# Attention's small uses of TensorE: sums placed three places ahead of the first spread, reciprocals made in PSUM, two sets kept

## The chip, the cores and the metric

One core of one Trainium2 chip runs the whole program. The metric is device time in microseconds (us), the median of three runs; lower is better. Engines: PE is TensorE, DVE is VectorE, ACT is ScalarE, POOL is GpSimd, SP only issues transfers here.

## The reference, cut to what matters

The model is a chain of six residual blocks on x of 8 x 512 tokens x 256 features, in float32: a mixture of experts (0.5x), attention, the same experts again (0.5x), an RWKV mixer (0.5x), a Mamba block, the mixer again (0.5x). The change lies in the second block alone, and there in the part behind the projections:

```python
sim = jnp.einsum('bhid,bhjd->bhij', q, k)          # 16 heads of 64, 512 queries, 512 keys
sim = jnp.tanh(sim / SOFTCLAMP) * SOFTCLAMP        # SOFTCLAMP = 50
attn = jax.nn.softmax(sim * DIM_HEAD ** (-0.5), axis=-1)
out = jnp.einsum('bhij,bhjd->bhid', attn, v)
out = out.transpose(0, 2, 1, 3).reshape(b, n, HEADS * DIM_HEAD)
return out @ Wo
```

Softmax needs a sum over the keys for each query and head, and a division by it. The kernel divides after the product with v: o = raw * (1 / sum).

## The kernel before, in words

The blocks run one after the other, with a barrier between them. `attention_stage` first makes q, k and v of all heads and stores them to memory; `attend` (lines 949 to 1285) does the rest. It goes over 8 batches (`over_batches`: batch 0 unrolled, batches 1 to 6 in a hardware loop, batch 7 unrolled), and in each over 8 pairs of heads. A pair is one **slot** p of the batch, and a slot has two **halves**. What each engine does in slot p, in its program's order:

- **PE**: scores of key blocks 0 and 1 of pair p (L1220, 12 matmuls), values of the pair before, second half (L1234, 8 matmuls that need its exponentials), then the small use of place (p, 0); scores of key blocks 2 and 3, values of pair p, first half, then the small use of place (p, 1).
- **ACT**: for each half two tanh (L1193) and one exp (L1198), from PSUM into `pr`.
- **POOL**: adds the four key blocks of `pr` into `total` (L1172, L1176), three additions a pair, both inputs in SBUF.
- **DVE** (`batch`, L1124): `turn_q` of the next pair (L1079, L1081, L1083), the use that answers to place (p-1, 1), `keep_raw` of pair p-1 (L1103: product with v from PSUM into `raw`), `turn_k` of the next pair (L1090, L1092, L1094), the use that answers to place (p, 0).
- **SP**: loads of later pairs, and at p = 7 the store of the batch before.

PE's values of (p, 0) wait until `keep_raw` of pair p-1 has freed the PSUM tile `pO`. The scores of a pair wait for its `turn_q` and `turn_k`.

A **small use** is one of 14 per batch, and each takes one of two banks of the PSUM tile `px` in turn. A use on PE waits until DVE has finished the use two before it (`px_free`). The three kinds are: **sums** 0 and 1 (L1247: the key blocks' total of 4 pairs is summed over partitions; DVE then makes the reciprocals of them: L1108 reciprocal into `rec`, L1111 its rounded part into `rec_both`, L1113 the rest, added into `rec_both`); **spread** 0 to 7 (L1251: the reciprocals of one pair are spread over the partitions; DVE multiplies `raw` by them, L1117); **out** 0 to 3 (L1256: product with Wo of 128 tokens; DVE adds it to x, L1122). Spreads 0 to 3 need sums 0, spreads 4 to 7 need sums 1, out 0 needs all eight multiplications.

The order is written out by hand in `later` and `own` (L998 to L1001). In a slot's place stands one use or none; uses in `later` belong to the batch before, and the one in `own` to the slot's own batch. What is left of batch 7 runs behind the loop (`epilogue`).

Of the kernel before, what the change touches and what calls it, by code (L numbers as in the profile page):

```python
# [5 lines left out]
F32 = mybir.dt.float32  # L6
BF16 = mybir.dt.bfloat16
F32R = mybir.dt.float32r
U32 = mybir.dt.uint32
ALU = mybir.AluOpType  # L10
# [3 lines left out]
P = 128  # L14
D = 256
KC = D // P
SEQ = 512
BATCH = 8
# [6 lines left out]
def wait_at(eng, sem, count, ready):  # L25

    if isinstance(count, int):
        eng.wait_ge(sem, count)  # L30
        return
    value = eng.snap(eng.to_reg(count))  # L32
    eng.wait_ge(ready, 1)
    eng.wait_ge(sem, value)
# [914 lines left out]
def attend(nc, const, x_all, out_dram, qkv_dram, wo_dram, gamma_dram):  # L949
# [10 lines left out]
    with ExitStack() as ctx:  # L960
# [10 lines left out]
        total = s.sb("total", [P, PAIRS, 2, SEQ])  # L971
        raw = s.sb("raw", [P, PAIRS, SEQ])
        o = s.sb("o", [P, PAIRS, SEQ])
        rec = s.sb("rec", [P, SEQ])
        rec_both = s.sb("rec_both", [P, SEQ], F32R)
        column = s.sb("column", [P, 2, 32])
        second = s.sb("second", [P, 1])
        spread = s.sb("spread", [P, 4, 2, DH], F32R)
# [15 lines left out]
        def row(p, v):  # L994
            return 32 * (2 * (p % 2) + v) + p // 2 % 2


        later = [((0, 0), "spread", 0), ((0, 1), "spread", 1), ((1, 0), "spread", 2), ((1, 1), "spread", 3),  # L998
                 ((2, 0), "sums", 1), ((3, 0), "spread", 4), ((3, 1), "spread", 5), ((4, 0), "spread", 6), ((4, 1), "spread", 7),
                 ((5, 0), "out", 0), ((5, 1), "out", 1), ((6, 0), "out", 2), ((6, 1), "out", 3)]  # L1000
        own = [((7, 0), "sums", 0)]  # L1001

        def use_at(n, slot, half):

            for k, (place, what, which) in enumerate(later + own):
                if place == (slot, half):
                    if isinstance(n, int) and n == 0:
                        return (what, n, which, k - len(later), (k - len(later)) % 2) if k >= len(later) else None
                    return what, (n if k >= len(later) else n - 1), which, USES * n + (k - len(later)), (k - len(later)) % 2
            return None  # L1010

        def epilogue(step):
            for k, (place, what, which) in enumerate(later):
                step(what, BATCH - 1, which, USES * BATCH + (k - len(later)), (k - len(later)) % 2)

        def over_batches(eng, batch):
            batch(0)
            with eng.Fori(1, BATCH - 1) as n:
                batch(n)
            batch(BATCH - 1)  # L1020
# [4 lines left out]
        with nc.Block() as block:  # L1025

            @block.sync
            def _(sp):
                def load_qk(n, p):
                    for c in range(4):  # L1030
                        rows = slice(32 * c, 32 * c + 32)
                        sp.dma_start(qk[rows, p % 4].rearrange("i a (b j) -> i (a b) j", j=32),
                                     qkv_dram[bass.ds(n, 1), p, 0:2, :, rows].rearrange("n a (b i) j -> i (n a b) j", i=32)
                                     ).then_inc(qk_landed[p % 4], 16)

                def load_v(n, p):
                    sp.dma_start(vs[:, p % 4], qkv_dram[bass.ds(n, 1), p, 2].rearrange("n (t p) d -> p (n t) d", p=P)
                                 ).then_inc(v_landed[p % 4], 16)

                def store(n):  # L1040
                    sp.dma_start(out_dram[bass.ds(n * SEQ, SEQ), :].rearrange("(t p) d -> p t d", p=P),
                                 x_all[:, bass.ds(n, 1)].rearrange("p g t d -> p (g t) d")).then_inc(stored, 16)

                def batch(n):
                    for p in range(PAIRS):
                        m = PAIRS * n + p
                        if not (isinstance(n, int) and n == BATCH - 1 and p >= PAIRS - 4):
                            coming = (n, p + 4) if p < 4 else (n + 1, p - 4)
                            wait_at(sp, k_turned, m + 1, ready)
                            load_qk(*coming)  # L1050
                            wait_at(sp, pv_ready, m + 3, ready)
                            load_v(*coming)
                        if p == 7 and not (isinstance(n, int) and n == 0):
                            wait_at(sp, px_free, USES * n + 2, ready)
                            store(n - 1)

                load_qk(0, 0)
                sp.dma_start(gamma[:], gamma_dram).then_inc(landed, 16)
                load_v(0, 0)
                for p in range(1, 4):  # L1060
                    load_qk(0, p)
                    load_v(0, p)
                sp.dma_start(wo[:], wo_dram).then_inc(wo_landed, 16)
                over_batches(sp, batch)
                sp.wait_ge(px_free, USES * BATCH + 2)
                store(BATCH - 1)
                sp.wait_ge(stored, 16 * BATCH)

            @block.vector
            def _(dve):  # L1070
# [26 lines left out]
                def keep_raw(n, p):  # L1097
                    m = PAIRS * n + p
                    wait_at(dve, pv_ready, m + 3, ready)
                    if not (isinstance(n, int) and n == 0):  # L1100

                        wait_at(dve, divided, m + (1 - PAIRS), ready)
                    dve.tensor_copy(raw[:, p, :], pO[:]).then_inc(raw_kept, 1)  # L1103

                def use(what, n, which, number, bank):
                    wait_at(dve, px_psum, number + 1, ready)
                    if what == "sums":
                        dve.reciprocal(rec[:], px[:, bank, :]).then_inc(rec_made, 1)  # L1108
                        wait_at(dve, rec_made, 2 * n + which + 1, ready)
                        dve.sem_inc(px_free, 1)  # L1110
                        dve.tensor_copy(rec_both[:], rec[:]).then_inc(rec_rounded, 1)  # L1111
                        wait_at(dve, rec_rounded, 2 * n + which + 1, ready)
                        dve.scalar_tensor_tensor(out=rec_both[:], in0=rec_both[:].bitcast(F32), scalar=second[:, 0:1], in1=rec[:],  # L1113
                                                 op0=ALU.mult, op1=ALU.add).then_inc(rec_ready, 1)
                    elif what == "spread":
                        wait_at(dve, raw_kept, PAIRS * n + which + 1, ready)
                        dve.tensor_tensor(o[:, which, :], raw[:, which, :], px[:, bank, :], ALU.mult).then_inc(divided, 1)  # L1117
                        wait_at(dve, divided, PAIRS * n + which + 1, ready)
                        dve.sem_inc(px_free, 1)
                    else:  # L1120
                        x = x_all[:, bass.ds(n, 1), which, :].rearrange("p g d -> p (g d)")
                        dve.tensor_tensor(x, x, px[:, bank, 0:D], ALU.add).then_inc(px_free, 1)  # L1122
# [35 lines left out]
                dve.tensor_scalar(second[:], second[:], -1.0, None, ALU.mult).then_inc(setup, 1)  # L1158
                dve.wait_ge(setup, 4)
                over_batches(dve, batch)  # L1160
                keep_raw(BATCH - 1, PAIRS - 1)
                epilogue(use)

# [50 lines left out]
            def _(pe):  # L1214
# [22 lines left out]
                        last.then_inc(pv_ready, 1)  # L1237

                def use(what, n, which, number, bank):
                    wait_at(pe, px_free, number + 1, ready)  # L1240
                    if what == "sums":
                        wait_at(pe, added, 3 * PAIRS * n + (12 * which + 18), ready)
                        for c in range(2):
                            for p in range(4 * which + 2 * c, 4 * which + 2 * c + 2):
                                for v in range(2):
                                    rows = slice(row(p, v) // 32 * 32, row(p, v) // 32 * 32 + 32)
                                    last = pe.matmul(px[rows, bank, :], column[:, c, :], total[:, p, v, :], start=(c == 0), stop=(c == 1),  # L1247
                                                     skip_group_check=True)
                    elif what == "spread":
                        wait_at(pe, rec_ready, 2 * n + (which // 4 + 1), ready)  # L1250
                        last = pe.matmul(px[:, bank, :], spread[:, which % 4].rearrange("p v d -> p (v d)"), rec_both[:], start=True, stop=True)  # L1251
                    else:
                        wait_at(pe, divided, PAIRS * n + PAIRS, ready)
                        tokens = slice(which * P, (which + 1) * P)
                        for p in range(PAIRS):
                            last = pe.matmul(px[:, bank, 0:D], o[:, p, tokens], wo[:, p, :], start=(p == 0), stop=(p == PAIRS - 1))  # L1256
                    last.then_inc(px_psum, 1)
# [1023 lines left out]
```

## Time and profile before

| what | us |
|---|---|
| median of 3 runs (lowest, highest) | 2664.59 (2662.28, 2668.45) |
| the profiled execution's own time | 2664.69 |
| its span in the trace | 2663.0 |
| `attend`, first score matmul to last addition to x | 775.1 to 1448.6 |
| PE busy over the whole span | 2119.7 (80%) |
| DVE busy over the whole span | 1616.1 (61%) |
| ACT, POOL busy over the whole span | 1189.0 (45%), 1154.3 (43%) |

All times in the rows are of one profiled execution. The span runs from its first to its last instruction, and 1.7 us of the execution's time lie outside it. "Busy" is time in which an engine works on an instruction; a PE matmul's end is modelled, and neighbours overlap by some 0.07 us, so that the distance from start to start is the better measure of what one takes.

### The profile page before, as it was taken

The page shows a single profiled execution, that of the slowest core. Times are in us where ns is not written, and L with a number is a line of the kernel's source. Part 1 is how long each engine was busy: PE and PEld are TensorE (multiplying, and loading weights), DVE is VectorE, ACT ScalarE, POOL GpSimd, SP SyncE. Part 2 cuts the span into 40 slices and gives each one's busy share as a digit, 9 for nine tenths or more (in the row PEclk, how much of TensorE's full clock was granted, in tenths as well). Part 3 has the DMA queues.
Part 4 walks back from the last instruction along what each step waited for, and adds up shares of the span by engine and source line. Part 5 has one row for each costly group of instructions (what it writes and reads, how often), then busy time and mean ns, then how long its engine had stood idle before and what let it go on. Part 6 is the DMA issues. An engine that isn't in the chain of part 4 may idle for free. (4 is left out here: it accounts for less than half of the span.)

```text
span 2663.0 us, 50589 instructions
## 1 busy us (share of the span) xinstructions
PE 2119.7 (80%) x14924; PEld 1484.3 (56%) x14924; DVE 1616.1 (61%) x2431; ACT 1189.0 (45%) x1396; POOL 1154.3 (43%) x712
## 2 busy tenths in 40 slices
PE   4079994999949999999996329996779943999968
PEld 1069993777824444444544129995555522666646
DVE  4933333676647667766674863333764577666667
ACT  2012222666649777776781102221224423666622
POOL 2025442777838667666672014442001121444400
PEclk9579996999979999999998759998889975999989
DMA  4949953666665434444430819983211100000001
GB/s 148 345 147 300 300 145 110 189 193 197 190 153 101 80 72 90 90 79 79 76 67 26 311 61 293 301 261 74 79 37 48 56 24 24 28 28 32 24 28 48
DMA packets 513027, 328.36 MB, mean 123 GB/s; under 512 B 278817, under 2 KB 479905, under 8 KB 500257
## 3 DMA queue, kind: packets, MB, share of 16 engines
q1 hardware_dynamic: 494496, 301.95, 38.8%
q0 software_dynamic: 18432, 25.18, 5.0%
q8 instruction: 53, 0.87, 0.1%
q14 instruction: 46, 0.37, 0.0%
HBM read 230.60 MB, written 100.66 MB: 124 GB/s over the span
## 5 line engine op out<-in xcount | busy, mean ns | idle before, releaser
L1176 POOL TENSOR_TENSOR attn_total<-attn_total,attn_pr 128x1024 f32<-128x1024 f32 x128 | 309.5, 2418 | 146.1 <-ACT attn_pr L1198 137.5
L1193 ACT ACTIVATE attn_pr<-attn_pS 128x1024 f32<-128x1024 f32 x256 | 247.6, 1019 | 173.1 <-PE attn_pS L1220 172.4
L1234 PE MATMUL attn_pO<-attn_pr,attn_vs 128*64 128x512 f32 x1024 | 248.0, 604 | 18.2 <-DVE attn_raw L1103 10.4
L1198 ACT ACTIVATE attn_pr<-attn_pr 128x2048 f32<-128x2048 f32 x128 | 244.9, 1913 | 9.8
L869 POOL TENSOR_TENSOR heads_rn<-heads_ss,const_minus_half 128x16 f32<-128x16 f32 x64 | 208.1, 3264 | 77.2 <-DVE heads_ss L825 76.4
L631 PE MATMUL moe_b_pH<-moe_b_xgT,moe_b_w 128*128 128x128 f32 x1536 | 186.2, 281 | 0.0
L631 PE MATMUL moe_a_pH<-moe_a_xgT,moe_a_w 128*128 128x128 f32 x1536 | 185.0, 280 | 0.0
L631 PEld LDWEIGHTS moe_b_pH<-moe_b_xgT,moe_b_w 128*128 128x128 f32 x1536 | 177.4, 194 | 7.9 <-issue 7.9
L631 PEld LDWEIGHTS moe_a_pH<-moe_a_xgT,moe_a_w 128*128 128x128 f32 x1536 | 176.2, 193 | 7.9 <-issue 7.9
L1172 POOL TENSOR_TENSOR attn_total<-attn_pr 128x1024 f32<-128x1024 f32 x64 | 152.0, 2376 | 60.6 <-ACT attn_pr L1198 60.0
L938 PE MATMUL heads_pc<-heads_w,heads_xT 128*128 128x512 f32 x384 | 153.3, 399 | 8.7 <-DVE heads_xT_lo L818 8.7
L702 DVE TENSOR_TENSOR moe_b_hb<-moe_b_pH,moe_b_b 128x1024 f32<-128x1024 f32 x48 | 58.8, 1225 | 164.1 <-PE moe_b_pH L631 164.1
L702 DVE TENSOR_TENSOR moe_a_hb<-moe_a_pH,moe_a_b 128x1024 f32<-128x1024 f32 x48 | 58.8, 1225 | 163.1 <-PE moe_a_pH L631 163.1
L938 PE MATMUL heads_pc<-heads_w,heads_xT_lo 128*128 128x512 f32 x384 | 153.7, 400 | 0.0
L938 PE MATMUL heads_pc<-heads_w_lo,heads_xT 128*128 128x512 f32 x384 | 153.1, 399 | 0.0
L882 ACT ACTIVATE heads_qkv<-heads_pc 128x512 f32<-128x512 f32 x192 | 113.5, 591 | 84.8 <-PE heads_pc L938 84.7
L1220 PE MATMUL attn_pS<-attn_qT,attn_kT 64*128 64x512 f32 x512 | 116.0, 446 | 35.1 <-DMA attn_wo<-in_wo 33.7
L1234 PEld LDWEIGHTS attn_pO<-attn_pr,attn_vs 128*64 128x64 f32 x1024 | 65.3, 136 | 138.3 <-issue 123.1
L829 DVE TENSOR_TENSOR heads_qkv<-heads_qkv,heads_rn 128x1024 f32<-128x1024 f32 x64 | 78.4, 1225 | 75.2 <-POOL heads_rn L869 75.2
L1256 PE MATMUL attn_px<-attn_wo,attn_o 128*128 128x256 f32 x512 | 120.7, 391 | 3.0 <-DVE attn_o L1117 2.0
L1962 POOL TENSOR_TENSOR mamba_scan_xw<-mamba_xs,mamba_weight 128x512 f32 x32 | 33.5, 1048 | 198.0 <-PE mamba_scan_p_y L2085 158.5
L1256 PEld LDWEIGHTS attn_px<-attn_wo,attn_o 128*128 128x128 f32 x512 | 96.9, 194 | 38.7 <-issue 24.9
(415 smaller groups left out, 4796.2 us busy)
## 6 DMA issues: line engine op xcount, KB each, us to landing
moe_a_w<-in_w SPq DMA_DIRECT2D x48, 1024.0 KB, 6.1
qkv<-heads_qkv SPq DMA_DIRECT2D x96, 512.0 KB, 3.3
moe_b_w<-in_w SPq DMA_DIRECT2D x48, 1024.0 KB, 6.1
attn_qk<-qkv SPq DMA_DIRECT2D x256, 128.0 KB, 3.1
attn_vs<-qkv SPq DMA_DIRECT2D x64, 256.0 KB, 2.9
moe_a_w<-in_w SPq DMA_DIRECT2D x48, 256.0 KB, 8.8
moe_b_w<-in_w SPq DMA_DIRECT2D x48, 256.0 KB, 8.4
all_x<-x SPq DMA_DIRECT2D x16, 512.0 KB, 6.3
```

The source lines that it names most:

```text
L631: last = pe.matmul(pH[:, v, j, :], w1[:, u, c, j * P:(j + 1) * P], xgT[:, v, c, :], start=(c == 0), stop=(c == KC - 1))
L702: dve.tensor_tensor(hb[:, u % 2], pH[:, u % 2], bias, ALU.add).then_inc(h_biased, 1)
L869: pool.tensor_tensor(rn[:, t, a], ss[:, t, a], const.minus_half[:, 0:HEADS], ALU.pow).then_inc(rn_ready, 1)
L882: act.activation(qkv[:, t, j // 2, heads, :], pc[:, j, :].rearrange("p (h d) -> p h d", d=DH), ACT.Copy).then_inc(chunk_kept, 1)
L938: last = pe.matmul(pc[:, j, :], x[:, c, tokens], by[:, c, columns], start=(c == 0 and m == 0), stop=(c == KC - 1 and m == 2))
L1172: pool.tensor_tensor(total[:, p], pr[:, b, :, 0, :], pr[:, b, :, 1, :], ALU.add).then_inc(added, 1)
L1176: pool.tensor_tensor(total[:, p], total[:, p], pr[:, b, :, j, :], ALU.add).then_inc(added, 1)
L1193: act.activation(pr[:, p % 2, :, j, :], pS[:, j % 2], ACT.Tanh).then_inc(tanh_ready, 1)
L1198: act.activation(keys, keys, ACT.Exp, scale=CLAMP * DH ** -0.5).then_inc(exp_ready, 1)
L1220: last = pe.matmul(pS[:, j % 2, v, :], keys[rows, p % 2, j * P:(j + 1) * P], queries[rows, p % 2, :], start=(k == 0), stop=(k == 2))
L1234: last = pe.matmul(pO[rows, :], vs[:, p % 4, j, rows], pr[:, p % 2, v, j, :], start=(j == 0), stop=(j == GT - 1))
L1256: last = pe.matmul(px[:, bank, 0:D], o[:, p, tokens], wo[:, p, :], start=(p == 0), stop=(p == PAIRS - 1))
```

## The change

The edit does four things, all in `attend`.

1. The two lists become one, `order`, whose last field says whether a use belongs to the batch before (1) or to the slot's own (0). Sums 0 goes from place (7, 0) to (6, 0), and spread 0 from (0, 0) of the next batch to (7, 1) of its own; sums 1 goes from (2, 0) to (1, 0); the other spreads and out 0 to out 2 move by one or two places. Out 3 stays at (6, 1). Empty places were (2, 1) and (7, 1), and are (2, 0) and (7, 0).
2. The reciprocal is written over the sums in `px`, and its rounded part and the rest read it there; the SBUF tile `rec` is gone.
3. `rec_both` has two sets, one for sums 0 and one for sums 1.
4. DVE frees the bank (`px_free`) behind the last of the three instructions and a wait for it, no longer behind the first. Where a place of the order has nothing to do (batch 0, and sums 0 in the epilogue) a use "none" only moves the two counters on. The counts that SP waits for before a store are raised to fit.

```diff
-        rec = s.sb("rec", [P, SEQ])
-        rec_both = s.sb("rec_both", [P, SEQ], F32R)
+        rec_both = s.sb("rec_both", [P, 2, SEQ], F32R)
...
-        later = [((0, 0), "spread", 0), ((0, 1), "spread", 1), ((1, 0), "spread", 2), ((1, 1), "spread", 3),
-                 ((2, 0), "sums", 1), ((3, 0), "spread", 4), ((3, 1), "spread", 5), ((4, 0), "spread", 6), ((4, 1), "spread", 7),
-                 ((5, 0), "out", 0), ((5, 1), "out", 1), ((6, 0), "out", 2), ((6, 1), "out", 3)]
-        own = [((7, 0), "sums", 0)]
+        order = [((0, 0), "spread", 1, 1), ((0, 1), "spread", 2, 1), ((1, 0), "sums", 1, 1), ((1, 1), "spread", 3, 1),
+                 ((2, 1), "spread", 4, 1), ((3, 0), "spread", 5, 1), ((3, 1), "spread", 6, 1), ((4, 0), "spread", 7, 1),
+                 ((4, 1), "out", 0, 1), ((5, 0), "out", 1, 1), ((5, 1), "out", 2, 1), ((6, 0), "sums", 0, 0),
+                 ((6, 1), "out", 3, 1), ((7, 1), "spread", 0, 0)]
+        FIRST_USE = 11
...
-            for k, (place, what, which) in enumerate(later):
-                step(what, BATCH - 1, which, USES * BATCH + (k - len(later)), (k - len(later)) % 2)
+            for k, (place, what, which, old) in enumerate(order[:FIRST_USE + 2]):
+                step(what if old else "none", BATCH - 1, which, USES * BATCH + (k - FIRST_USE), (k - FIRST_USE) % 2)
...
                     wait_at(dve, px_psum, number + 1, ready)
-                    if what == "sums":
-                        dve.reciprocal(rec[:], px[:, bank, :]).then_inc(rec_made, 1)
+                    if what == "none":
+                        dve.wait_ge(px_free, number + 2)
+                        dve.sem_inc(px_free, 1)
+                    elif what == "sums":
+                        rec, both = px[:, bank, :], rec_both[:, which, :]
+                        dve.reciprocal(rec, rec).then_inc(rec_made, 1)
                         wait_at(dve, rec_made, 2 * n + which + 1, ready)
+                        dve.tensor_copy(both, rec).then_inc(rec_rounded, 1)
+                        wait_at(dve, rec_rounded, 2 * n + which + 1, ready)
+                        dve.scalar_tensor_tensor(out=both, in0=both.bitcast(F32), scalar=second[:, 0:1], in1=rec,
+                                                 op0=ALU.mult, op1=ALU.add).then_inc(rec_ready, 1)
+                        wait_at(dve, rec_ready, 2 * n + which + 1, ready)
                         dve.sem_inc(px_free, 1)
-                        dve.tensor_copy(rec_both[:], rec[:]).then_inc(rec_rounded, 1)
-                        wait_at(dve, rec_rounded, 2 * n + which + 1, ready)
-                        dve.scalar_tensor_tensor(out=rec_both[:], in0=rec_both[:].bitcast(F32), scalar=second[:, 0:1], in1=rec[:],
-                                                 op0=ALU.mult, op1=ALU.add).then_inc(rec_ready, 1)
...
                 over_batches(dve, batch)
+                use(*use_at(BATCH - 1, PAIRS - 1, 1))
                 keep_raw(BATCH - 1, PAIRS - 1)
                 epilogue(use)
...
                 def use(what, n, which, number, bank):
+                    if what == "none":
+                        pe.wait_ge(px_psum, number)
+                        pe.sem_inc(px_psum, 1)
+                        return
...
-                        last = pe.matmul(px[:, bank, :], spread[:, which % 4].rearrange("p v d -> p (v d)"), rec_both[:], start=True, stop=True)
+                        last = pe.matmul(px[:, bank, :], spread[:, which % 4].rearrange("p v d -> p (v d)"), rec_both[:, which // 4, :], start=True, stop=True)
```

## Rows read from the trace of the kernel before

**Rows 1.** Busy time by stretch, each from one sums 0 to the next.
```profile
core 0: us, PE busy (x) PEld busy (x) DVE busy (x) ACT busy (x) POOL busy (x), PEclk, DMA share, GB/s
833.29:913.95 80.66, 77.62 (x426) 39.48 (x424) 56.69 (x74) 61.48 (x49) 60.53 (x26) 1.00 0.43 79
...
996.92:1079.91 82.99, 77.80 (x426) 39.80 (x424) 58.47 (x74) 61.30 (x49) 57.54 (x24) 1.00 0.43 82
...
1328.88:1408.31 79.43, 77.28 (x426) 39.01 (x425) 54.34 (x71) 61.07 (x49) 57.65 (x24) 1.00 0.32 67
```

**Rows 2.** Who waited for whom, 996.92 to 1079.91: us, times, longest.
```profile
PE attn_px L1251 <- DVE attn_rec_both L1113: 2.8, 2, 1.5
...
PE attn_pO L1234 <- DVE attn_raw L1103: 1.7, 2, 0.9
```

**Rows 3.** PE in order of time behind sums 0: start, us, what, [idle before].
```profile
1079.91 1.92 PE L1247 MATMUL attn_px<-attn_total,attn_column 128*32 128x512 f32 x16
1081.77 0.51 PE L1220 MATMUL attn_pS<-attn_qT,attn_kT 64*128 64x512 f32 x2
...
1083.37 1.94 PE L1234 MATMUL attn_pO<-attn_pr,attn_vs 128*64 128x512 f32 x8
...
1090.17 0.47 PE L1251 MATMUL attn_px<-attn_rec_both,attn_spread 128*128 128x512 f32 x1 [1.31 <-DVE attn_rec_both L1113]
...
1093.12 1.94 PE L1234 MATMUL attn_pO<-attn_pr,attn_vs 128*64 128x512 f32 x8 [0.88 <-DVE attn_raw L1103]
```

**Rows 4.** PE in order of time behind sums 1.
```profile
1023.90 1.92 PE L1247 MATMUL attn_px<-attn_total,attn_column 128*32 128x512 f32 x16
...
1034.35 0.47 PE L1251 MATMUL attn_px<-attn_rec_both,attn_spread 128*128 128x512 f32 x1 [1.49 <-DVE attn_rec_both L1113]
...
1037.29 1.94 PE L1234 MATMUL attn_pO<-attn_pr,attn_vs 128*64 128x512 f32 x8 [0.87 <-DVE attn_raw L1103]
...
1051.51 3.69 PE L1256 MATMUL attn_px<-attn_wo,attn_o 128*128 128x256 f32 x16 [0.34 <-DVE attn_o L1117]
```

**Rows 5.** DVE in order of time behind sums 1.
```profile
1024.69 0.69 DVE L1103 COPY attn_raw<-attn_pO 128x512 f32<-128x512 f32 x1 [0.49 <-DVE attn_o L1117]
...
1027.52 3.35 DVE L1108 RECIPROCAL attn_rec<-attn_px 128x512 f32<-128x512 f32 x1
...
1031.55 2.65 DVE L1113 SCALAR_TENSOR_TENSOR attn_rec_both<-attn_rec_both,attn_second,attn_rec 128x512 fp32r<-128x512 f32 x1
...
1036.47 0.68 DVE L1103 COPY attn_raw<-attn_pO 128x512 f32<-128x512 f32 x1
...
1040.63 0.73 DVE L1079 STREAM_TRANSPOSE attn_flat<-attn_qk 128x512 f32<-128x512 f32 x1 [0.67 <-issue]
...
1048.33 0.73 DVE L1079 STREAM_TRANSPOSE attn_flat<-attn_qk 128x512 f32<-128x512 f32 x1 [0.67 <-issue]
```

**Rows 6.** Groups of instructions, 996.92 to 1079.91: busy us, mean ns | idle before.
```profile
L1083 DVE SCALAR_TENSOR_TENSOR attn_qT_lo<-attn_flat,attn_scale,attn_qT 128x512 fp32r<-128x512 f32 x8 | 6.0, 751 | 0.8
...
L1092 DVE CAST attn_kT<-attn_flat 128x512 fp32r<-128x512 f32 x8 | 5.5, 692 | 0.8
...
L1113 DVE SCALAR_TENSOR_TENSOR attn_rec_both<-attn_rec_both,attn_second,attn_rec 128x512 fp32r<-128x512 f32 x2 | 5.5, 2760 | 0.2
...
L1117 DVE TENSOR_TENSOR attn_o<-attn_raw,attn_px 128x512 f32<-128x512 f32 x8 | 5.4, 678 | 0.0
...
L1111 DVE CAST attn_rec_both<-attn_rec 128x512 fp32r<-128x512 f32 x2 | 0.9, 427 | 0.3
```

**Rows 7.** DVE and POOL in order of time in batch 7.
```profile
1362.26 0.75 DVE L1113 SCALAR_TENSOR_TENSOR attn_rec_both<-attn_rec_both,attn_second,attn_rec 128x512 fp32r<-128x512 f32 x1
...
1362.31 5.41 POOL L1176 TENSOR_TENSOR attn_total<-attn_total,attn_pr 128x1024 f32<-128x1024 f32 x2 [2.00 <-ACT attn_pr L1198]
```

**Rows 8.** PE and POOL in order of time in the epilogue.
```profile
1415.13 4.80 POOL L1176 TENSOR_TENSOR attn_total<-attn_total,attn_pr 128x1024 f32<-128x1024 f32 x2 [2.84 <-ACT attn_pr L1198]
...
1427.18 1.19 PE L1251 MATMUL attn_px<-attn_rec_both,attn_spread 128*128 128x512 f32 x2 [4.94 <-DVE attn_rec_both L1113]
```

More of the change, by code:

```diff
@@ L995, in row @@
             return 32 * (2 * (p % 2) + v) + p // 2 % 2
-        later = [((0, 0), "spread", 0), ((0, 1), "spread", 1), ((1, 0), "spread", 2), ((1, 1), "spread", 3),
-                 ((2, 0), "sums", 1), ((3, 0), "spread", 4), ((3, 1), "spread", 5), ((4, 0), "spread", 6), ((4, 1), "spread", 7),
-                 ((5, 0), "out", 0), ((5, 1), "out", 1), ((6, 0), "out", 2), ((6, 1), "out", 3)]
-        own = [((7, 0), "sums", 0)]
+        order = [((0, 0), "spread", 1, 1), ((0, 1), "spread", 2, 1), ((1, 0), "sums", 1, 1), ((1, 1), "spread", 3, 1),
[3 more added lines that the diff above has]
+        FIRST_USE = 11
         def use_at(n, slot, half):
-            for k, (place, what, which) in enumerate(later + own):
+            for k, (place, what, which, old) in enumerate(order):
                 if place == (slot, half):
-                    if isinstance(n, int) and n == 0:
-                        return (what, n, which, k - len(later), (k - len(later)) % 2) if k >= len(later) else None
-                    return what, (n if k >= len(later) else n - 1), which, USES * n + (k - len(later)), (k - len(later)) % 2
+                    number = USES * n + (k - FIRST_USE)
+                    if isinstance(n, int) and n == 0 and old:
+                        return ("none", n, which, number, (k - FIRST_USE) % 2) if k > FIRST_USE else None
+                    return what, (n - 1 if old else n), which, number, (k - FIRST_USE) % 2
             return None
         def epilogue(step):
-            for k, (place, what, which) in enumerate(later):
-                step(what, BATCH - 1, which, USES * BATCH + (k - len(later)), (k - len(later)) % 2)
+            for k, (place, what, which, old) in enumerate(order[:FIRST_USE + 2]):
+                step(what if old else "none", BATCH - 1, which, USES * BATCH + (k - FIRST_USE), (k - FIRST_USE) % 2)
         def over_batches(eng, batch):
@@ L1053, in batch @@
                         if p == 7 and not (isinstance(n, int) and n == 0):
-                            wait_at(sp, px_free, USES * n + 2, ready)
+                            wait_at(sp, px_free, USES * n + 4, ready)
                             store(n - 1)
@@ L1064, in _ @@
                 over_batches(sp, batch)
-                sp.wait_ge(px_free, USES * BATCH + 2)
+                sp.wait_ge(px_free, USES * BATCH + 4)
                 store(BATCH - 1)
```

## The prediction

> **What bounds the kernel now.** I read the busy time by stretch first. `attend` is periodic: from the sums 0 of one batch to that of the next it takes 82.99 us, and in these PE is busy for 77.80, ACT for 61.30, DVE for 58.47, POOL for 57.54, at a granted clock of 1.00 [rows 1]. PE is the bound, and what it does not work are its waits. The list of waits gives them: it waits 2.8 us in two times for the reciprocals' last instruction (L1113) and 1.7 us in two times for `keep_raw` (L1103) [rows 2].
>
> The order of time shows where. From row to row, sums take PE 1.86 us (1079.91 to 1081.77), the scores of half a slot 1.60 (to 1083.37; I use 1.59) [rows 3]. The other steps: values 1.87 (1.94 less the overlap of 0.07), a spread 0.43, an out 3.65, which together give an out half of 7.1. Back to back, sums, scores, values, scores, values, spread, scores are 10.80 us to the next values. Behind sums 0 these values start 13.21 us later (1079.91 to 1093.12), so 2.4 us are lost, most of it in front of spread 0 (1.31) and of the values (0.88) [rows 3]. Behind sums 1 they start after 13.39 us (1023.90 to 1037.29), 2.6 lost, by waits of 1.49 and 0.87 [rows 4]. To out 0 it is 27.61 us where back to back is 24.34 (10.80 and 13.54 for four values, three spreads and three scores more): 3.27 lost in all behind sums 1, with 0.34 in front of out 0 as the last of it [rows 4]. Behind sums 0 the same count is 2.65 with the small gaps. So a batch is 77.1 us of PE steps (2 x 24.34 and 4 x 7.1) and 5.9 of waits. The stretch before the unrolled batch 7's end confirms the floor: it took 79.43 us [rows 1], with 2.3 of waits behind sums 0 and none behind sums 1.
>
> The cause of the waits is DVE's order. Behind sums 1 it has to do `keep_raw` and `turn_k`, then the reciprocal (3.35), its rounded part (0.43) and the rest (2.65), 1027.52 to 1034.20; then `turn_q`, and only then `keep_raw` at 1036.47, which PE's values wait for [rows 5].
>
> **Part by part. The three DVE instructions.** L1113 took 2760 ns, twice a batch; it reads `rec_both` and `rec` in SBUF. L1083 is the same operation on the same shape with one input in PSUM, and takes 751 [rows 6]. In batch 7 L1113 itself took 0.75, where it started 0.05 us ahead of POOL's addition, and POOL's pair of additions then took 5.41 [rows 7] against 4.80 for such a pair alone [rows 8]. So some 2 us of the 2.76 are a wait for POOL, which has both inputs in SBUF too. With `rec` in PSUM I take 0.75 (bounds 0.68, as L1117 with SBUF and PSUM inputs, and 2.87, if the wait for POOL stays). The Trainium skill says this as a rule (SBUF — State Buffer, Who interferes with whom): a DVE instruction with two SBUF inputs contends with a GpSimd instruction that reads SBUF, one with a single SBUF input outside the 2-port modes does not. By that rule, the trace agrees: 751 against 2760 ns.
>
> The rounded part (L1111) reads SBUF at 427 ns; from PSUM I take 0.69, as L1092 does this very cast at 692 [rows 6] (bounds 0.43 and 0.75). Cost 0.26. The reciprocal reads PSUM already and now also writes it. No row has a DVE instruction with both ends in PSUM. I take 3.35 unchanged (bounds 3.35 and, if write and read took turns, 6.7), since at 3.35 it is far longer than any copy of that shape and so not bound by moving data.
>
> The added wait behind L1113 is like the one behind each L1117 (wait for its own end, free the bank), and behind that one `turn_q` starts 0.67 us later [rows 5], where today it starts at once. Cost 0.74 (bounds 0, 0.75). What is queued behind it on DVE is `turn_q` and then everything that PE waits for. Nobody waits for the bank itself: the use two places on is a spread that needs the reciprocals anyway.
>
> **Sums 0 at (6, 0).** I lay out DVE from the start of sums 0 = 0. `keep_raw` starts at 0.39, `turn_k` ends at 3.3, reciprocal 3.23 to 6.58, cast 6.71 to 7.40, rest 7.51 to 8.26, gap, `turn_q` 8.92 to 11.28, addition of out 3 to 11.7, `keep_raw` of pair 6 at 12.8 (when its values are done) to 13.5. PE: sums to 1.86, scores, values to 5.32, out 3 to 8.97, scores, values to 12.43, scores to 14.02. Its values of (7, 0) need 13.5 and start on time; spread 0 at 15.9 finds the reciprocals ready since 8.3. Out 3, 3.65 us of PE, now lies between sums 0 and its spread and covers the chain with over 1.5 us to spare. Of 2.65 us lost, 0.1 stays (a plain half has 3.46 us of PE, and ACT needs 61.30 / 16 = 3.83 a half [rows 1]).
>
> **Sums 1 at (1, 0).** DVE is less late here, so the reciprocal starts at 3.23 and not at 3.62. Then as above to the end of `turn_q` at 11.28. But now a use stands in (1, 1): spread 3's multiplication (0.68, to 11.96) and the wait behind it (0.49, as at 1024.69) come ahead of `keep_raw` of pair 1, which is 12.45 to 13.14. PE's values of (2, 0) start at 13.28; back to back they would at 10.80. So 2.48 us are lost here, where today's 2.6 are: what L1113 gives (1.9) goes to the cast, the wait and the multiplication. Spread 4 itself no longer waits. From there DVE (7.70 us for a slot with two spreads, 1040.63 to 1048.33 [rows 5]) is just ahead of PE (2 x 3.89 and ACT's pace): `keep_raw` of pairs 2 and 3 is in time, and spread 7's multiplication ends 0.14 us late for out 0. With 0.1 for ACT, 2.7 us are lost instead of 3.27.
>
> POOL's sums of pair 7 end some 5 us ahead of sums 1, SP's stores wait for the same out 3 at the same place, and the second set of `rec_both` keeps the reciprocals of sums 1 from overwriting what spread 3 still reads. These three cost and give nothing; without the second set sums 1 would have to wait for spread 3.
>
> A period thus becomes 77.1 + 0.1 + 2.7 = 79.9 us, 3.05 less.
>
> **The ends.** The five periods between sums 0 of batches 1 and 6: 5 x 3.05 = 15.3. The first (80.66 us [rows 1]) already has a short L1113 and little wait: 0.8. In the last, 79.43, sums 0's 2.3 of waits go but unrolled batch 7's sums 1, today without a wait, gets 1.15 (unrolled gaps are shorter): 1.05 less. The epilogue gets longer. Sums 0 now delays the last scores by 1.86, of which today's wait for the last exponential hid 1.4: +0.5. Sums 1 comes two spreads earlier, but POOL's last addition ends at 1419.93 [rows 8] and holds it: only -0.3. PE stands 4.94 us for the reciprocals today [rows 8]; the cast adds 0.26, and spread 3's multiplication is now behind them: +0.5 together. Out 3 takes out 2's bank, since the empty use lies between, and waits for its addition (0.42 and two signals): +0.65. Together +1.3.
>
> Sum: -15.3 - 0.8 - 1.05 + 1.3 = -15.9 against the profiled execution's 2664.7, of which the runs' median (2664.59) is no different: 2648.8. All stages behind start after a barrier and move as they are.
>
> **The rivals.**
> (a) The wait behind L1113 costs nothing, because DVE's following waits run beside it. Then sums 1 loses 1.74 instead of 2.48: 0.74 x 6 = 4.4 less, 2644.4. For it: today's gap behind L1113 is none. Against it: every L1117 shows 0.49 or 0.67. Chance 0.14.
> (b) L1113 still waits for POOL, as one input stays in SBUF. Its 2.1 us more make 0.6 of loss at sums 0 and 4.6 at sums 1, a period of 82.6: 2662. Against it stand L1083 and L1117, each with an input in SBUF and never slow. Chance 0.05.
> (c) Slower: a reciprocal from PSUM into PSUM takes twice as long. At 6.7 us the chain behind sums 0 is 1.9 too late even for out 3's cover, sums 1 loses 5.8, and a period is 85.1: +2.2 x 5, and +3 at the ends: 2679. The gain is used up when the chain grows by 2.3 us: sums 1 pays all of it, sums 0 what is beyond 1.6. For it speaks only that no row shows the form; against it that the instruction is not bound by moving data. Chance 0.04.
> The Trainium skill has a rule against the move to PSUM (VectorE: DVE Perf Modes, Why PSUM operands drop a tier): fp32 with a PSUM operand runs at single rate. The trace agrees for the copy, 427 against 692 ns, and it would leave the 3.35 us as they are, since their source is in PSUM today.
>
> **How the numbers follow.** Main case 0.75 (2648.8, its own range 2645 to 2653, for a loss of 1.8 to 3.1 us at sums 1), (a) 0.14, (b) 0.05, (c) 0.04, something else 0.02. The range 2643 to 2655 holds the main case and (a). About 0.2%, or 5.3 us, is what a measurement of this kernel can tell from no change. Faster by more: main case and (a), and a little of the rest, 0.91; within it: (b), 0.05; slower 0.04.
>
> **What would show it.** Right: L1113 at 0.75 in all 16; no wait of PE's spreads on it inside the batches; one wait a batch on L1103, in front of the values of (2, 0), of 2 to 2.5 us; periods of 79.9; a wait in front of out 3 in the epilogue. Wrong: L1108 longer than 3.4, L1113 over 1 us, a second wait on L1103 behind sums 0, waits in front of out 0 over 0.5, or a granted clock below 1.00 in the periods.

## The result, and the profile after

The change brings 0.17%: 2657.57 us (median of 20 runs, 2652.02 to 2663.60) against 2662.43 (20 runs, 2657.28 to 2669.87), ratio 0.9983 with a 95% interval of 0.9975 to 0.9990. That is 4.9 us, under a third of the 15.9 forecast and outside the range, though on the side that was forecast.

The traces put it where it was made. From the first score matmul to the last addition to x, `attend` took 673.5 us before and 669.0 after (775.04 to 1444.00), 4.5 less. The profiled execution itself, at 2652.0, is the lowest of the 20: the stages behind `attend` took another 8 us less in it than in the one before. Nothing in the change reaches them, and the medians don't show it. So I compare `attend` and its periods, and not spans. The periods repeat from batch to batch within some 0.1 us.

Busy time by stretch of the changed kernel, each stretch again from one sums 0 to the next, the last from sums 0 of batch 7 to the end of `attend`:

```profile
core 0: us, PE busy (x) PEld busy (x) DVE busy (x) ACT busy (x) POOL busy (x), PEclk, DMA share, GB/s
825.64:902.63 76.99, 73.91 (x411) 36.60 (x409) 54.83 (x73) 61.37 (x49) 59.73 (x26) 1.00 0.44 83
902.63:984.49 81.86, 78.95 (x427) 39.51 (x425) 55.24 (x74) 61.18 (x49) 56.80 (x24) 0.98 0.44 83
984.49:1066.41 81.92, 79.03 (x427) 39.53 (x425) 55.24 (x74) 61.19 (x49) 56.83 (x24) 0.98 0.44 83
1312.15:1390.83 78.68, 77.21 (x427) 38.97 (x425) 55.23 (x74) 61.22 (x49) 56.92 (x24) 1.00 0.36 71
1390.83:1444.00 53.17, 42.70 (x190) 25.05 (x188) 21.11 (x25) 12.94 (x10) 14.23 (x6) 0.84 0.03 10
```

A period is 81.92 us, where [rows 1] have 82.99 and the forecast 79.9. DVE has 3.2 us less to do. But PE, which does the same matmuls, is busy for 79.03 us and not for 77.80, and its clock column says 0.98 where it said 1.00. (The stretches at the ends don't compare with [rows 1] one to one: sums 0 stands two halves earlier, so the first has one out less, 411 matmuls against 426, and the last, which here holds the epilogue too, one more.)

PE's waits in the period 984.49 to 1066.41 (total us, times, longest), against [rows 2]:

```profile
PE attn_pO L1243 <- DVE attn_raw L1106: 2.4, 1, 2.4
...
PE attn_pO L1243 <- issue: 0.4, 1, 0.4
```

One long wait is left of the four, the one forecast in front of the values of (2, 0), and 0.4 us of a kind that was not forecast. The groups of the same period, for [rows 6]:

```profile
L1243 PE MATMUL attn_pO<-attn_pr,attn_vs 128*64 128x512 f32 x130 | 33.1, 629 | 2.9 <-DVE attn_raw L1106 2.4 <-issue 0.4
...
L1115 DVE RECIPROCAL attn_px<-attn_px 128x512 f32<-128x512 f32 x2 | 6.7, 3356 | 0.0
...
L1119 DVE SCALAR_TENSOR_TENSOR attn_rec_both<-attn_rec_both,attn_second,attn_px 128x512 fp32r<-128x512 f32 x2 | 1.5, 746 | 0.2
L1117 DVE CAST attn_rec_both<-attn_px 128x512 fp32r<-128x512 f32 x2 | 1.4, 690 | 0.2
```

The three DVE instructions are as forecast: 746, 690 and 3356 ns. What is new is in the first line: the values' matmuls average 629 ns, and 604 before. In order of time behind sums 1, against [rows 4]:

```profile
1012.67 1.92 PE L1260 MATMUL attn_px<-attn_total,attn_column 128*32 128x512 f32 x16
...
1020.01 1.94 PE L1243 MATMUL attn_pO<-attn_pr,attn_vs 128*64 128x512 f32 x8
...
1025.92 3.48 PE L1243 MATMUL attn_pO<-attn_pr,attn_vs 128*64 128x512 f32 x8 [2.39 <-DVE attn_raw L1106]
1029.33 0.49 PE L1264 MATMUL attn_px<-attn_rec_both,attn_spread 128*128 128x512 f32 x1
```

The values of (2, 0) start 13.25 us after sums 1 (forecast 13.28). But these 8 matmuls take 3.48 us where the same 8 take 1.94 everywhere else. The windows of the wait, of those values and of what follows have the reason in the clock column, the third number from the end:

```profile
1023.53:1025.90 2.37, 0.00 (x1) 0.01 (x1) 1.88 (x4) 2.28 (x3) 2.37 (x2) 0.95 1.02 206
1025.92:1029.33 3.41, 3.41 (x8) 0.83 (x8) 2.77 (x5) 1.34 (x1) 2.90 (x2) 0.54 0.50 78
1029.33:1033.00 3.67, 3.67 (x23) 1.72 (x21) 1.93 (x3) 2.07 (x3) 3.02 (x2) 1.00 0.00 0
```

The granted clock falls near the end of the 2.39 us wait, stands at 0.54 of full over the values (the lower of its two levels, 1.2 GHz, for nearly all of them), and is at 1.00 again behind them. The Trainium skill describes such a gate (TensorE: Matmul & The Clock Gate, Part 1): after idleness it passes only half of the clock's pulses. The trace agrees, with 3.41 us start to start against 1.87.

DVE in order of time in the same place, for [rows 5]:

```profile
1019.35 0.69 DVE L1117 CAST attn_rec_both<-attn_px 128x512 fp32r<-128x512 f32 x1
1020.15 0.75 DVE L1119 SCALAR_TENSOR_TENSOR attn_rec_both<-attn_rec_both,attn_second,attn_px 128x512 fp32r<-128x512 f32 x1
1021.56 0.73 DVE L1082 STREAM_TRANSPOSE attn_flat<-attn_qk 128x512 f32<-128x512 f32 x1 [0.67 <-DVE attn_rec_both L1119]
...
1023.92 0.68 DVE L1125 TENSOR_TENSOR attn_o<-attn_raw,attn_px 128x512 f32<-128x512 f32 x1
1025.08 0.69 DVE L1106 COPY attn_raw<-attn_pO 128x512 f32<-128x512 f32 x1 [0.49 <-DVE attn_o L1125]
```

It holds the two pieces that stretch the wait: 0.67 us behind the added wait, and the multiplication with the 0.49 behind it in front of `keep_raw`.

### The profile page after: what moved, and what is told of

It reads as the page before. It is cut to its first block and busy times, and to the rows that moved or that the text cites. A ratio compares the mean times of both kernels' runs of the same rounds, so it can differ in the third digit from the quotient of the medians.

```text
span 2650.3 us, 50617 instructions
## 1 busy us (share of the span) xinstructions
PE 2128.5 (80%) x14924; PEld 1485.8 (56%) x14924; DVE 1597.3 (60%) x2431; ACT 1188.4 (45%) x1396; POOL 1149.1 (43%) x712
## 5 line engine op out<-in xcount | busy, mean ns | idle before, releaser
L1243 PE MATMUL attn_pO<-attn_pr,attn_vs 128*64 128x512 f32 x1024 | 255.7, 620 | 24.8 <-DVE attn_raw L1106 15.9
```

The source lines that it names most:

```text
L1243: last = pe.matmul(pO[rows, :], vs[:, p % 4, j, rows], pr[:, p % 2, v, j, :], start=(j == 0), stop=(j == GT - 1))
```

## The experiments

All against the kernel before on the same chip; "period" is between sums 0 of two batches inside the loop. "Start to start" is the distance from the start of one step of PE to that of the next.

| kernel | median us | ratio (95%) | period | PE's long waits in a period | `attend` |
|---|---|---|---|---|---|
| before (four sets of runs) | 2662.4 to 2664.4 | 1 | 82.99 | 1.31, 0.87; 1.49, 0.87 | 673.5 |
| changed | 2657.57 | 0.9983 (0.9975 to 0.9990) | 81.92 | 2.39 | 669.0 |
| changed_again | 2658.24 | 0.9981 (0.9970 to 0.9991) | 81.96 | 2.40 | 667.7 |
| split_wait | 2650.39 | 0.9945 (0.9926 to 0.9964) | 80.36 | 1.21, 1.12 | 661.6 |
| psum_old_order | 2655.00 | 0.9967 (0.9955 to 0.9978) | 81.51 | 1.64; 1.52 | 665.3 |
| order_only | 2668.80 | 1.0016 (1.0004 to 1.0028) | 83.17, 84.07 in turn | 3.53 | 679.0 |
| late_mult_no_wait | 2640.11 | 0.9907 (0.9889 to 0.9924) | 79.05 | 0.47 | 650.4 |
| no_added_wait | 2646.65 | 0.9934 (0.9918 to 0.9951) | 79.82 | 1.64 | 657.2 |
| longer_wait_old_order | one run, 2659.88 | | 82.11 | 2.19; 1.54 | 671.1 |
| exp_wait_last | 2635.45 | 0.9894 (0.9878 to 0.9911) | 78.54 | 0.72 | 648.5 |
| psum_old_order_no_wait | 2644.89 | 0.9935 (0.9918 to 0.9952) | 80.11 | 0.92; 0.89 | 656.8 |
| keep_busy | 2654.41 | 0.9962 (0.9947 to 0.9977) | 80.62 | 0.33 | 662.0 |
| longer_wait_twice | one run, 2669.84 | | 82.72 and 83.74 | 0.61, 2.20; 1.17 | 676.3 |

**split_wait.** The same work on DVE, the wait cut in two:

```diff
+                            if p == 2:
+                                keep_raw(n, p - 1)
                             here = use_at(*((n, p - 1, 1) if p else (n - 1, PAIRS - 1, 1)))
                             if here:
                                 use(*here)
-                            keep_raw(*((n, p - 1) if p else (n - 1, PAIRS - 1)))
+                            if p != 2:
+                                keep_raw(*((n, p - 1) if p else (n - 1, PAIRS - 1)))
```

> The changed kernel with one thing moved on VectorE: in slot 2 keep_raw of pair 1 comes ahead of spread 3's multiplication, not behind it. All of DVE's work up to turn_k stays the same. Theory (clock): the 2.4 us wait of PE in front of the values of (2, 0) lets the granted clock fall, and the values then take 3.48 us instead of 1.94. Here the wait is cut in two, about 1.2 us in front of the values and about 1.1 us in front of the next scores (they wait for turn_k), with the same sum; both are shorter than the 1.49 us that cost no clock in the kernel before. Values of (2, 0) then take 1.94 us and a period goes from 81.92 to 80.3-80.5 us, the whole about 10 us under the changed kernel. Rival (place): the slow values belong to the place behind sums 1 and DVE's work there, not to the length of the wait: 3.48 us stay, period 81.9, time as the changed kernel.

PE in order of time behind sums 1:

```profile
1024.01 1.94 PE L1246 MATMUL attn_pO<-attn_pr,attn_vs 128*64 128x512 f32 x8 [1.21 <-DVE attn_raw L1106]
1025.88 0.49 PE L1267 MATMUL attn_px<-attn_rec_both,attn_spread 128*128 128x512 f32 x1
1027.49 0.50 PE L1232 MATMUL attn_pS<-attn_qT,attn_kT 64*128 64x512 f32 x2 [1.12 <-DVE attn_kT_lo L1097]
```

1.21 and 1.12 make 2.33, hardly less than 2.39 (start to start both kernels lose 2.45), but the values take 1.94 us and the period is 80.36: 1.56 us less for the same waiting. So one long pause costs something beside its own time that two short ones don't, and the place alone costs nothing.

**psum_old_order.** The new reciprocals, two sets and added wait, with the old lists `later` and `own`; the use "none" never occurs.

> The old order of the small uses (sums 0 at (7, 0), sums 1 at (2, 0)) with the new reciprocals: made in PSUM, two sets, bank freed behind the added wait. Theory: L1113's 2.76 us become 0.75, cast 0.69, added wait 0.74. PE loses 1.3 us in front of the values behind sums 0 and 1.7-1.8 behind sums 1, each under the length that costs clock, so a period is 80.2-80.5 us against 82.99 before and 81.92 in the changed kernel; attend some 18 us shorter than before, time about 2645. Rival (the order is what gains): the period is no better than the changed kernel's 81.9.

Waits of 1.64 and 1.52 us, all values of the loop at 1.94, but the period came out at 81.51, 1.0 to 1.3 over the forecast. Start to start these two waits and the one in front of out 0 make 3.7 us (1.71, 1.60, 0.41); with 77.1 that is 80.8. The other 0.7 is spread over six gaps of 0.06 to 0.17 a period, which I had left out. It is still under the changed kernel's 81.92: as it stands, the new order makes the period longer than its own reciprocals alone do. The medians say the same (0.9967 against 0.9983), but their intervals overlap by 0.0003; the periods, and `attend` with 665.3 against 669.0 and 667.7, are the better evidence.

**order_only.** The changed kernel with `rec` back in SBUF:

```diff
-                        rec, both = px[:, bank, :], rec_both[:, which, :]
-                        dve.reciprocal(rec, rec).then_inc(rec_made, 1)
+                        both = rec_both[:, which, :]
+                        dve.reciprocal(rec[:], px[:, bank, :]).then_inc(rec_made, 1)
                         wait_at(dve, rec_made, 2 * n + which + 1, ready)
+                        dve.sem_inc(px_free, 1)
```

> The new order and the two sets, with the old reciprocals through the SBUF tile rec and the bank freed behind the first instruction. Theory (clock): L1113 is held by POOL again (2.7-2.9 us at both sums). Out 3 covers it behind sums 0 (0.5 us lost); behind sums 1 the values of (2, 0) wait 3.4-3.5 us, the clock falls and they take 3.5 us or more: period 82.9-83.3, no better than before. Rival (no clock cost, only the wait): period 81.2, some 10 us under the kernel before.

```profile
1032.29 3.68 PE L1243 MATMUL attn_pO<-attn_pr,attn_vs 128*64 128x512 f32 x8 [3.53 <-DVE attn_raw L1107]
1035.90 0.79 PE L1264 MATMUL attn_px<-attn_rec_both,attn_spread 128*128 128x512 f32 x1
1036.62 0.79 PE L1229 MATMUL attn_pS<-attn_qT,attn_kT 64*128 64x512 f32 x2
```

PE in order of time. A wait of 3.53 us, and now the spread (0.79, else 0.50) and the first scores are slow too. The period was 83.17 us, as forecast, in every other batch, and 84.07 in those between. The order alone (with the second set) is slower than the kernel before, by 0.16%. The instruction that was L1113 took 2.86 to 2.89 us at every sums of the loop again, so the 0.75 of the changed kernel comes from PSUM and not from where it now stands.

**late_mult_no_wait.** Spread 3's multiplication behind `turn_k`, and no wait behind L1119:

```diff
-                            if here:
+                            if here and p != 2:
                                 use(*here)
...
-                        here = use_at(n, p, 0)
+                        here = use_at(n, 1, 1) if p == 2 else use_at(n, p, 0)
...
-                        wait_at(dve, rec_ready, 2 * n + which + 1, ready)
                         dve.sem_inc(px_free, 1)
```

> The changed kernel with spread 3's multiplication moved behind turn_k of slot 2 on VectorE, and without the added wait behind the reciprocals' last instruction (the bank's next writer, a spread, waits for that instruction anyway). Theory: the chain in front of keep_raw of pair 1 is 1.17 + 0.74 us shorter, the wait in front of the values of (2, 0) falls from 2.39 to 0.5-0.6 us, the values take 1.94 us again, and the period is 78.2-78.5 us against 81.92: 3.5 x 6 = 21 us under the changed kernel, 2636 or so, if nothing else becomes late. Rival (DVE only moves its lateness): the late multiplication makes spread 5 or turn_q wait, and a period stays over 80 us.

The wait is 0.47 us and the values 1.94. The period, 79.05, missed the forecast 78.2 to 78.5: it keeps 0.44 at (7, 0), which the changed kernel has too, 0.38 in front of out 0, and small gaps. 2640.1 us beats both kernels.

**no_added_wait.** That last line alone taken out of the changed kernel.

> The changed kernel without the added wait behind the reciprocals' last instruction (the bank is given free at once; its next writer, a spread, waits for that instruction anyway). Theory (clock): the wait in front of the values of (2, 0) falls from 2.39 by 0.74 to 1.65 us, a length that cost no clock in the old order with PSUM reciprocals (1.64), so the values take 1.94 us and a period is 79.6 us against 81.92: the 0.74 of the wait and 1.54 of the clock. Rival (the clock falls at any wait at this place, or already at 1.65 us): the period is 81.2.

1.64 us of waiting, values 1.94, period 79.82 (forecast 79.6). The shorter wait gives 0.74 us and the clock 1.54; 0.2 comes back as a gap behind the next spread, so that 2.10 are left. One wait behind one DVE instruction cost some 11 us of the whole.

**longer_wait_old_order.** A useless transpose ahead of sums 0's reciprocal, in psum_old_order:

```diff
                         rec, both = px[:, bank, :], rec_both[:, which, :]
+                        if which == 0:
+                            dve.transpose(extra[:], wo[:, 0:2, :].rearrange("p a d -> p (a d)"))
```

> The old order with the new reciprocals (period 81.50, PE's waits 1.64 us behind sums 0 and 1.52 behind sums 1), and one more VectorE instruction without use, a 128x512 transpose from SBUF into a tile that nobody reads (0.72 us), ahead of the reciprocal of sums 0 alone. It is there only to make the wait longer. Theory (clock, by length of the wait): behind sums 0 the wait becomes 2.3-2.4 us, and the values there take 3.4-3.5 us; behind sums 1 nothing changes. Period 83.7-83.9. Rival (the slow values belong to the place (2, 0) of the new order): all values 1.94 us, period 82.2-82.3.

The outcome lay between the two. The wait became 2.18 to 2.21 us, less than meant, and only one of five was followed by slow values: windows of those behind 2.21 and of the next batch's behind 2.19.

```profile
934.30:937.60 3.30, 3.30 (x9) 0.86 (x9) 2.44 (x5) 1.20 (x1) 2.87 (x2) 0.55 0.92 145
1017.42:1019.30 1.88, 1.88 (x9) 0.56 (x9) 1.67 (x3) 1.30 (x1) 1.44 (x2) 1.00 1.12 176
```

The rival that only the place (2, 0) is slow falls by that one (old order, behind sums 0, clock 0.55). Its period was 1.1 us longer.

**exp_wait_last.** late_mult_no_wait with the waits of PE's `values` in another order:

```diff
-                    wait_at(pe, exp_ready, 2 * m + (a + 1), ready)
                     if a == 0:
                         wait_at(pe, v_landed[p % 4], 32 * n + (16 * (p // 4) + 16), ready)
                         if not (isinstance(n, int) and m == 0):
                             wait_at(pe, raw_kept, m, ready)
+                    wait_at(pe, exp_ready, 2 * m + (a + 1), ready)
```

> The kernel with the late multiplication and without the added wait (period 79.05), and on PE one order of waits changed: in front of the first half of the values the wait for the exponentials comes last, behind those for v and for keep_raw, which are fulfilled earlier. Theory (queue): the values of (7, 0) start 0.53 us after the exponential's end, while second halves, which have that one wait, start 0.14 us after; the 0.4 is the handling of the two later waits, which have to be worked through after the first is fulfilled. With the order changed the 0.44 us gap at (7, 0) goes, and a period is 78.6. Rival (the 0.44 us is something else, the profile puts it to issue): the gap stays, period 79.05.

ACT and PE of the changed kernel in order of time, the exponential of (7, 0) and the values behind it (it ends at 998.46, they start at 999.00):

```profile
996.55 1.91 ACT L1207 ACTIVATE attn_pr<-attn_pr 128x2048 f32<-128x2048 f32 x1
...
999.00 1.94 PE L1243 MATMUL attn_pO<-attn_pr,attn_vs 128*64 128x512 f32 x8 [0.43 <-issue]
```

The same two in this kernel (995.14 and 995.28):

```profile
993.22 1.92 ACT L1206 ACTIVATE attn_pr<-attn_pr 128x2048 f32<-128x2048 f32 x1
...
995.28 1.94 PE L1242 MATMUL attn_pO<-attn_pr,attn_vs 128*64 128x512 f32 x8
```

0.54 became 0.14, and the period 78.54, as forecast. That the period fits is in part luck: the small gaps at other slots, 0.5 us in sum, went too, while the waits at (2, 0) and in front of out 0 grew from 0.47 and 0.38 to 0.72 and 0.52. 2635.45 us, ratio 0.9894, is the fastest of all.

**psum_old_order_no_wait.** psum_old_order without the added wait.

> The old order with the new reciprocals and without the added wait: both PE waits become 0.74 us shorter (0.9 and 0.8). Theory: period 80.0 (81.50 less 2 x 0.74), attend some 653. Against it stand 79.6 for the new order without the added wait, and 79.05 for the new order with the late multiplication too: so the new order is worth 0.4 to 0.9 us a period once the long wait is gone. Rival (the order is worth nothing): 79.6 or less.

The period is 80.11. With the added wait gone from both, the new order is 0.3 us a period better (79.82), too little for the medians (0.9934, 0.9935), and 1.1 with the late multiplication (79.05). It needs the latter: the empty place (2, 0) helps only if DVE fills it.

**keep_busy.** The changed kernel with useless matmuls in the wait:

```diff
+                        if p == 2 and not (isinstance(n, int) and n == 0):
+                            wait_at(pe, px_free, USES * n - 6, ready)
+                            wait_at(pe, rec_ready, 2 * n, ready)
+                            for _ in range(8):
+                                pe.matmul(px[:, 1, :], spread[:, 0].rearrange("p v d -> p (v d)"), rec_both[:, 1, :], start=True, stop=True)
                         values(n, p, 0)
```

> The changed kernel with eight more matmuls on PE, without use (each the first spread's weights over the second set of reciprocals, into the free bank that spread 4 overwrites afterwards), in the wait in front of the values of (2, 0). PE's queue waits for the reciprocals, not for keep_raw, to start them; they take 8 x 0.22 = 1.8 us of the 2.39. Theory (clock): PE does 48 x 0.22 = 12 us of useless work more in attend, but its longest pause is 0.6-0.7 us, the clock doesn't fall, the values take 1.94 us, and a period goes from 81.92 to 80.4 us: some 9 us faster than the changed kernel. Rival (the slow values come from something other than the pause, such as contention with DVE's keep_raw in PSUM): 3.48 us stay, period 81.9.

```profile
1022.93 2.14 PE L1290 MATMUL attn_px<-attn_rec_both,attn_spread 128*128 128x512 f32 x8
1025.40 1.94 PE L1243 MATMUL attn_pO<-attn_pr,attn_vs 128*64 128x512 f32 x8 [0.33 <-DVE attn_raw L1106]
```

PE does 7 x 8 matmuls more, 2.07 us a batch, and the kernel gets faster: `attend` 662.0 us against 669.0 and 667.7, the median 2654.4 against 2658.2 on the same chip (the intervals of the two ratios overlap by 0.0007), the period 80.62 against 81.92 and 81.96, in every batch. `keep_raw` falls into the same moment, so contention with it is out. It is the pause of PE that costs.

**longer_wait_twice.** As longer_wait_old_order with two transposes.

> As longer_wait_old_order, with two useless transposes (2 x 0.72 us) ahead of the reciprocal of sums 0. There one made the wait behind sums 0 2.19 us, and the values stayed at 1.94 us in most batches, but took 3.31 once, behind a wait of 2.21. Theory (clock, by length of the wait): with two the wait is 2.9 us, and the values behind it take 3.3-3.7 us in every batch, in the old order too; behind sums 1 (1.54) they stay 1.94. Period 84.3-84.6 against 82.1. Rival (only the place (2, 0) of the new order is slow): 1.94 us, period 82.8.

The forecast missed. The second transpose moved the wait rather than lengthened it: spread 0 now waits 0.61 us for the reciprocals, and the values again only 2.20. Two of five were followed by slow values (3.05 us start to start), the others by 1.87. The two kernels show the edge from both sides and no more.

**changed_again.**

> The changed kernel as it is, on the same chip as the two others. Every theory expects its time as before: period 81.9 us, 3.48 us for the values of (2, 0) in batches 1 to 6, 2656-2658 us.

Period 81.96, ratio 0.9981. The slow stretch lay differently: the granted clock was 1.00 over the whole wait of (2, 0) and fell only behind it, the values took 2.96 to 3.12 us, and the spread (0.80) and the first scores behind them were slow as well; the sum was the same to 0.05 us.

All waits of PE on `keep_raw` in the loop, each with the time from the start of the values behind it to the next PE step (1.87 is full clock):

| wait, us | kernels | behind it |
|---|---|---|
| 0.28 to 1.89 | all kernels that have such a wait | 1.86 or 1.87, all |
| 2.17 to 2.21 | longer_wait_old_order, longer_wait_twice | 1.86 or 1.87 seven times, 3.04 to 3.23 three times |
| 2.36 to 2.41 | changed, changed_again | 2.89 to 3.42; 1.87 in the first batch of each |
| 3.5 | order_only | 3.48 to 3.62, all |

A second place shows how little the length alone tells here. In front of the very first values of `attend`, in batch 0, PE waits for ACT's exponential. In nine traces this pause was 2.17 to 2.30 us: behind it the values took 1.86 or 1.87 us in three (before, keep_busy, no_added_wait) and 3.19 to 3.57 in six. A pause of 2.26 us, the same to 0.01, was followed by either. There the granted clock had come up from 0.50 only shortly before the pause (in the kernel before 0.50 over 775.91 to 777.91, 0.98 over the 2.2 us behind), so the cases are not of one kind with those in the loop. But between 2.1 and 2.4 us the length alone does not decide, and each `attend` above holds up to 1.7 us of this chance.

## Why the prediction was wrong

**The step that failed** is "So 2.48 us are lost here" under sums 1. The wait was right (2.39 in the profile's count, 2.45 start to start against 2.48), its price was not. I took a wait of PE for its own length. In the kernel before, the loss of 2.6 us behind sums 1 was two pauses, 1.49 and 0.87 [rows 4]; in the changed kernel the same loss is one pause, and behind it PE runs at half clock for some 3 us, 1.54 us more. I compared only the sums, 2.48 against 2.6, and called it even. The rows that should have warned me were there. PEclk 1.00 in each of [rows 1] is a clock with no pause over 1.5 us. And the epilogue had the price: behind the pause of 4.94 us two spreads took 1.19 us [rows 8], where two take 0.74 ahead of it. PE in order of time, and the window behind the pause, both of the kernel before:

```profile
1416.97 0.74 PE L1251 MATMUL attn_px<-attn_rec_both,attn_spread 128*128 128x512 f32 x2
...
1427.18:1431.50 4.32, 2.78 (x4) 1.05 (x4) 2.75 (x4) 0.00 (x0) 0.00 (x0) 0.50 0.00 0
```

The prediction uses the wait of [rows 8], but neither the 1.19 beside it nor the clock of 0.50. I named a clock below 1.00 as a sign that the prediction is wrong, but gave it neither a mechanism nor a chance; it should have been a rival, as the loop held no pause of 2.4 us and so no price for one. split_wait, keep_busy and no_added_wait show it from three sides. Five batches at 1.54 us are 7.7 us: without them the median would be some 2650, inside the range, and split_wait measured 2650.4.

**The sum.** Of the 11.4 us between forecast (15.9) and `attend` (4.5), 5 x 1.98 lie in the five periods: 1.54 each for the clock, 0.4 at (7, 0) (0.5 where the forecast has 0.1), and small gaps of some 0.2, less 0.14 that out 0 no longer waits. The other 1.4 lie in the ends.

**Sums 0.** "Out 3 covers it" held: PE waits for DVE nowhere between sums 0 and sums 1. But "0.1 stays" was mis-sized: the values of (7, 0) lose 0.5. I had taken the exponential's end plus 0.14 as their start, from second halves; a first half has two waits more behind it in PE's queue, and started 0.54 later. exp_wait_last shows that it is this.

**The DVE instructions.** 0.75 in all 16 (forecast 0.75), cast 0.69 (0.69), reciprocal 3.36 (3.35), gap behind the added wait 0.67 (0.66 to 0.74). Rivals (a), (b) and (c) all fell: the gap was there, POOL never held L1119, and a reciprocal from PSUM into PSUM takes no longer.

**Behind sums 1.** Spread 4 didn't wait, `keep_raw` of pairs 2 and 3 was in time, out 0 did not wait at all (forecast 0.14).

**The ends.** Forecast 0.55 us less, measured 0.9 more (4.54 less in `attend`, of which 5.41 are the five periods). The epilogue has the clock again: behind a wait of 2.36 us for POOL's last addition the sums took 2.48 us and not 1.92, and the spread 0.80 and not 0.50. (In changed_again, behind 2.35, they took 1.92 and 0.50.) Slow spreads and outs behind the wait for the reciprocals are in both kernels. How the 0.9 divides over the ends was not measured. The wait in front of out 3 was there, with 0.52:

```profile
1413.55 2.48 PE L1260 MATMUL attn_px<-attn_total,attn_column 128*32 128x512 f32 x16 [2.36 <-POOL attn_total L1185]
1415.96 0.80 PE L1264 MATMUL attn_px<-attn_rec_both,attn_spread 128*128 128x512 f32 x1
...
1439.82 3.72 PE L1269 MATMUL attn_px<-attn_wo,attn_o 128*128 128x256 f32 x16 [0.52 <-DVEq L1112]
```

**What stays open.** Why pauses of 2.2 us, alike to 0.01, are now followed by the lower clock and now not, and why the first batch of the loop escapes it at 2.36 and 2.37, no run here tells. The 0.7 us of small gaps in psum_old_order's period were not taken apart; exp_wait_last had only one of this size, so the order of waits may be behind part of them.

## What to carry to other kernels

Where PE is the bound, don't add up its waits: look how long each single one is, and give a pause that is longer than any in the loop a case of its own, with slow matmuls behind it. Its price may stand elsewhere in the same trace, as it did here in the epilogue: look behind the long pauses at the ends. Two pauses of 1.2 us were 1.6 us a batch cheaper than one of 2.4, and useless matmuls in the pause paid for themselves.

When work is moved so that a chain is covered, lay out what stands in front of the next thing that PE needs on the other engine. Here the new order covered sums 0 and put a multiplication and a wait in front of sums 1's `keep_raw`; moving the one and dropping the other, which nobody needed, took the gain over the kernel before from 5 us to 23.

Of several waits in front of an instruction, the one that is fulfilled last should stand last.

## What the runs showed of the hardware

- The granted clock stood at 0.54 over 3.41 us behind a pause of 2.39 us, and at 0.50 over the 3.61 us behind one of 3.53 (order_only). Behind every wait on `keep_raw` up to 1.89 us the values took 1.86 or 1.87 us, their time at full clock.
- Pauses of 2.17 to 2.30 us were followed by slow values in 9 cases of 19, pauses of 2.36 to 2.41 on `keep_raw` in 10 of 12.
- In a loop whose waits compare with registers, two already fulfilled waits behind the last one cost 0.4 us of PE (0.54 against 0.14 us from the exponential's end to the matmul).
- A VectorE reciprocal over its own input in PSUM took 3356 ns, and 3349 from PSUM into SBUF; `scalar_tensor_tensor` with one input in SBUF and one in PSUM took 746 ns beside a working POOL, and 2.86 to 2.89 us with both in SBUF (order_only, inside the loop).
